# Layer 1: attention unrolled over two PSUM sets, the shared network inside the routing, the choice in two parts, rows stored multiplied by their scores

### What does this kernel compute?

```python
# layer 1, attention: one head over all 256 columns, 77 keys
qp = q @ Wq + bq; kp = k @ Wk + bk; vp = v @ Wv + bv
attn = softmax(einsum('bqe,bke->bqk', qp, kp) / sqrt(256))
x = x + einsum('bqk,bke->bqe', attn, vp)          # q = layernorm(x)
# layer 1, experts
xt = layernorm(x).reshape(-1, 256)
scores = softmax(xt @ gate_w.T)
top_scores, sel = top_k(scores, 2)
routed_in = xt[token_idx] * top_scores_sorted[:, None]   # sorted by expert
for e in range(8):
    h = silu(xe @ w1[e]) * (xe @ w3[e])
    out_routed = out_routed + where(m, h @ w2[e], 0.0)
out = (silu(xt @ w1s[0]) * (xt @ w3s[0])) @ w2s[0]        # shared network
out = out.at[token_idx].add(out_routed)
x = x + out
```

### What does the change do?

In layer 1 each engine's loop over groups becomes an unrolled list. Attention uses PSUM banks 0 to 2 for even groups and 3 to 5 for odd ones, the router banks 6 and 7. ScalarE makes the first normalisation (`centred`), with two more small GpSimd operations for its bias; VectorE makes two of the four additions of expert rows where it made one. The normalised rows of all groups and their transposes are kept, and the shared network of groups 1 to 3 runs after the choice or between the routing's steps. `choose` runs on tiles 0 to 11 and then on 12 to 15, in both layers. The one-hot matrices are made on VectorE, a quarter at a time; GpSimd's multiplication goes, in both layers. ScalarE multiplies each normalised row by its first and by its second score, both copies are stored (`xm_d` has twice the rows), and the gather reads the copy that it needs: the scores no longer go through the inversion, and the scaling after the gather goes.

```diff
-        xm_d = nc.dram_tensor("xm_d", [NT * P, D], f32).ap()
+        xm_d = nc.dram_tensor("xm_d", [TOP * NT * P, D], f32).ap()
...
+        xnb = sb("xnb", [P, NT, D])
+        tb_hi = sb("tb_hi", [P, NG, KC, GW], f32r)
...
+        def shared_weights(w):
+            return w[:, G0:NB0, :].rearrange("p b n -> p (b n)")[:, 0:3 * KC * D].rearrange("p (w c n) -> p w c n", w=3, c=KC)
+        ws_hi, ws_lo = shared_weights(w_hi), shared_weights(w_lo)
+        ohb = [w[:, 0:G0, :].rearrange("p b n -> p (b n)").rearrange("p (c t q) -> p c t q", c=2, t=NT) for w in (w_lo, w_hi)]
+        tb_lo = [w_lo[:, b, :].rearrange("p (c n) -> p c n", c=KC) for b in (0, 2, 1, 3)]
+        hs_hi, hs_lo = (h[:, 2:4, :, :].rearrange("p q j n -> p q (j n)") for h in (h_hi, h_lo))
+        sgs, hfs = (wr[:, b, :].rearrange("p (c n) -> p c n", c=KC) for b in (4, 5))
+        once = [na["x"][:, :, :]] + [b[:, :, :, :].rearrange("p a b n -> p (a b) n") for b in (ye, xr)]
+        once += [sg[:, :, :].rearrange("p a (b n) -> p (a b) n", n=D)]
...
+        def chosen(k):
+            return (slice(0, NT - GT), slice(NT - GT, NT))[k]
...
+            for g in range(NG):
+                sp.wait_ge(xs_ok, g + 1)
+                sp.dma_start(rows(xm_d, g), once[g][:, :, :]).then_inc(xn_st, 16)
+                sp.dma_start(rows(xm_d, NG + g), xnb[:, g * GT:(g + 1) * GT, :]).then_inc(xn_st, 16)
...
-            def weigh_one_hots(n, r):
-                for h in range(2):
-                    pool.wait_ge(r["place"], h + 1)
-                    ts = slice(h * NT // 2, (h + 1) * NT // 2)
-                    for c in range(2):
-                        for k, val in enumerate((tok1[:, c, ts], s_hi32[:, c, ts])[:1 if n == 0 else 2]):
-                            ins = g.tensor_tensor(oha[:, c, ts, k, 0:COLS[n]], oh_a[:, c, ts, 0:COLS[n]], b_tile(val, COLS[n]), ALU.mult)
-                    ins.then_inc(r["oha"], 1)
...
+            def root_of(n, k, gr):
+                q = gr % 2
+                pool.wait_ge(n["var"], NG + gr + 1)
+                if gr >= 2:
+                    pool.wait_ge(n["xn"], NG + gr - 1)
+                alone(pool)
+                link(g.tensor_scalar(rs1[k][:, q, :], mv1[k][:, q, :, 1], EPS, None, ALU.add))
+                ins = g.tensor_tensor(rs1[k][:, q, :], rs1[k][:, q, :], mhalf[:, :], ALU.pow)
+                if k == "a":
+                    link(ins)
+                    link(g.tensor_tensor(nm1[:, q, :], mv1[k][:, q, :, 0], rs1[k][:, q, :], ALU.mult))
+                    ins = g.tensor_scalar(nm1[:, q, :], nm1[:, q, :], -1.0, None, ALU.mult)
+                ins.then_inc(n["rstd"], 1)
+            root_of(na, "a", 0)
+            root_of(na, "a", 1)
+            add_experts(2)
+            add_experts(3)
+            root_of(na, "a", 2)
+            root_of(na, "a", 3)
+            for gr in range(NG):
+                root_of(nb, "b", gr)
...
+            def centred(g):
+                act.wait_ge(na["rstd"], NG + g + 1)
+                act.wait_ge(na["mm"], KC * (NG + g))
+                for j in range(GT):
+                    ins = s.activation(na["x"][:, j, :], x_all[:, g * GT + j, :], ACT.Identity, bias=nm1[:, g % 2, j:j + 1],
+                                       scale=rs1["a"][:, g % 2, j:j + 1])
+                ins.then_inc(na["xn"], 1)
...
+            def scaled(g):
+                act.wait_ge(r1["msk"], g // (NG - 1) + 1)
+                for j in range(GT):
+                    t = g * GT + j
+                    s.activation(once[g][:, j, :], xnb[:, t, :], ACT.Copy, scale=top[:, 0, t:t + 1])
+                for j in range(GT):
+                    t = g * GT + j
+                    ins = s.activation(xnb[:, t, :], xnb[:, t, :], ACT.Copy, scale=top[:, 1, t:t + 1])
+                ins.then_inc(xs_ok, 1)
...
+            centred(0)
+            keyed_hi(0)
+            centred(1)
+            biased(0)
+            keyed_hi(1)
+            weigh(0)
+            biased(1)
+            turned_hi1(0)
+            weigh(1)
+            centred(2)
+            turned_hi1(1)
+            keyed_hi(2)
+            centred(3)
+            biased(2)
+            keyed_hi(3)
+            normed_hi(0)
+            weigh(2)
+            biased(3)
+            copy_logits1(0)
+            turned_hi1(2)
+            weigh(3)
+            turned_hi1(3)
+            normed_hi(1)
+            copy_logits1(1)
+            normed_hi(2)
+            gate_shared(0)
+            shared_hi(0)
+            copy_logits1(2)
+            exponents(r1, 0)
+            normed_hi(3)
+            copy_logits1(3)
+            exponents(r1, 1)
+            gate_shared(1)
+            scaled(0)
+            shared_hi(1)
+            scaled(1)
+            scaled(2)
+            gate_shared(2)
+            scaled(3)
...
-            def scale1(i, p):
-                act.wait_ge(f1["x_in"][p], 32 * (i + 1))
-                alone(act)
-                s.activation(xr[:, p, 0, :], xr[:, p, 0, :], ACT.Copy, scale=score[:, ds(4 * i + 2 * p, 1)]
-                             ).then_inc(x_sc[0], 1)
...
+            act.wait_ge(r1["inv"], 1)
             w1_hi(0, 0, 0)
+            shared_hi(2)
+            gate_shared(3)
             w1_hi(0, 1, 0)
...
+            def exceed(r, k):
+                ts = chosen(k)
+                link(v.tensor_reduce(mx[:, ts], lg[:, ts, :], AX.X, ALU.max))
+                sub(pr[:, ts, :], lg[:, ts, :], b_tile(mx[:, ts])).then_inc(r["sub"], 1)
+            def choose(r, k):
+                ts = chosen(k)
+                dve.wait_ge(r["exp"], k + 1)
+                link(v.tensor_reduce(mx[:, ts], pr[:, ts, :], AX.X, ALU.add))
+                link(v.reciprocal(mx[:, ts], mx[:, ts]))
+                link(v.tensor_tensor(pr[:, ts, :], pr[:, ts, :], b_tile(mx[:, ts]), ALU.mult))
+                for c in range(2):
+                    link(v.tensor_reduce(top[:, c, ts], pr[:, ts, :], AX.X, ALU.max))
+                    link(v.tensor_tensor(key[:, ts, :], pr[:, ts, :], b_tile(top[:, c, ts]), ALU.is_equal))
+                    link(v.tensor_tensor(key[:, ts, :], key[:, ts, :], rank_e[:, ts, :], ALU.mult))
+                    link(v.tensor_reduce(mx[:, ts], key[:, ts, :], AX.X, ALU.max))
+                    link(v.tensor_tensor(oh[:, c, ts, :], key[:, ts, :], b_tile(mx[:, ts]), ALU.is_equal))
+                    if c == 0:
+                        link(v.scalar_tensor_tensor(pr[:, ts, :], oh[:, 0, ts, :], -2.0, pr[:, ts, :], ALU.mult, ALU.add))
+                v.tensor_tensor(msk[:, ts, :], oh[:, 0, ts, :], oh[:, 1, ts, :], ALU.add).then_inc(r["msk"], 1)
...
+                w = COLS[n]
+                for h in range(NG):
+                    ts = slice(h * GT, (h + 1) * GT)
                     for c in range(2):
-                        ins = v.tensor_tensor(oh_a[:, c, ts, 0:COLS[n]], b_row(iota_h[:, 0:COLS[n]], NT // 2),
-                                              b_tile(sa_f[:, c, ts], COLS[n]), ALU.is_equal)
-                    ins.then_inc(r["place"], 1)
+                        ins = v.tensor_tensor(oh_a[:, c, ts, 0:w], b_row(iota_h[:, 0:w], GT), b_tile(sa_f[:, c, ts], w),
+                                              ALU.is_equal)
+                    link(ins)
+                    for c in range(2):
+                        v.tensor_tensor(oha[:, c, ts, 0:w], oh_a[:, c, ts, 0:w], b_tile(tok1[:, c, ts], w), ALU.mult)
+                    for c in range(2):
+                        ins = v.tensor_tensor(ohb[n][:, c, ts, :], b_row(iota_p[:, :], GT), b_tile(sb_f[:, c, ts], P), ALU.is_equal)
+                    ins.then_inc(r["hot"], 1)
...
+            def statistics1(n, k, g):
+                q = g % 2
+                if k == "a" and g >= 2:
+                    dve.wait_ge(x2_ok, g - 1)
+                if k == "b":
+                    dve.wait_ge(x3_ok, GT * (g + 1))
+                alone(dve)
+                if g >= 2:
+                    dve.wait_ge(n["rstd"], NG + g - 1)
+                for j in range(GT):
+                    ins = v.bn_stats(st1[k][:, q, j, :], x_all[:, g * GT + j, :])
+                link(ins)
+                for j in range(GT):
+                    ins = v.bn_aggr(mv1[k][:, q, j, :], st1[k][:, q, j, :])
+                ins.then_inc(n["var"], 1)
...
+            def residual1(g):
+                dve.wait_ge(l_exp, GT * (g + 1))
+                link(v.reciprocal(den1[:, g % 2, :], den1[:, g % 2, :]))
+                for j in range(GT):
+                    dve.wait_ge(o1_mm, GT * g + 2 * (j // 2) + 2)
+                    xt = x_all[:, g * GT + j, :]
+                    v.scalar_tensor_tensor(xt, ps[:, 3 * (g % 2) + j // 2, (j % 2) * D:(j % 2 + 1) * D],
+                                           den1[:, g % 2, j:j + 1], xt, ALU.mult, ALU.add).then_inc(x3_ok, 1)
+            def normalise1(g):
+                dve.wait_ge(nb["rstd"], NG + g + 1)
+                for j in range(GT):
+                    t = g * GT + j
```

(245 more changed lines are left out.)

431 lines of the change are left out of this document (107 added, 324 removed).

### What does the profiler show before the change?

One profiled execution on the slowest core, in us unless ns is written; L12 is line 12 of the kernel. 1 busy time (PEld: TensorE's weight loads), 2 busy tenths in 40 slices (PEclk: granted clock), 3 DMA queues, 4 the chain that ended last, 5 costly groups with the idle time before them and its releaser, 6 DMA issues.

```text
span 916.8 us, 14571 instructions
## 1 busy us (share of the span) xinstructions
PE 748.0 (82%) x5028; PEld 656.8 (72%) x5028; DVE 622.5 (68%) x1070; ACT 489.3 (53%) x820; POOL 334.3 (36%) x331
## 2 busy tenths in 40 slices
PE   3999999961599999999999999952698737988880
PEld 3566776731599998999999999941476537987870
DVE  4756544348676868878778686845797765776654
ACT  1366546310366767767677676731245315776750
POOL 7266547311222212221222322112421075777750
PEclk9999999975599999999999999995599958999995
DMA  4000000000764857757576766624000025777648
GB/s 158 1 1 0 24 1 24 24 24 32 250 210 181 287 179 257 260 203 266 198 270 225 247 225 247 204 93 145 23 24 23 24 92 163 236 242 224 202 142 292
DMA packets 52702, 135.76 MB, mean 148 GB/s; under 512 B 7009, under 2 KB 21730, under 8 KB 52642
## 3 DMA queue, kind: packets, MB, share of 16 engines
q1 hardware_dynamic: 44482, 112.68, 36.2%
q0 software_dynamic: 8160, 22.29, 7.5%
HBM read 117.52 MB, written 17.43 MB: 147 GB/s over the span
## 4 chain that ended last, share of the span: by engine, by line
PE 51%; DVE 15%; POOL 12%; issue 11%; DMA 6%; ACT 5%; SPq 1%; POOLq 0%; DVEq 0%; ACTq 0%
PE ps L310 46%; POOL p_lo L638 4%; DMA xr<-xm_d,gat 3%; DVE w_lo L1060 3%; DVE x_a L1077 2%; POOL y_d L671 2%; ACT w_hi L732 1%; POOL xr L663 1%; PE ps L1997 1%; POOL oha L656 1%; PE ps L1953 1%; POOL a_lo L617 1%; DMA h_lo<-y_d 1%; PE ps L1944 1%; DVE x_all L1564 1%
## 5 line engine op out<-in xcount | busy, mean ns | idle before, releaser
L1060 DVE TENSOR_TENSOR w_lo<-wr,w_hi 128x1024 fp32r<-128x1024 f32 (+1 forms) x190 | 219.3, 1159 | 38.1 <-ACT w_hi L732 37.4
L732 ACT ACTIVATE w_hi<-wr 128x1024 fp32r<-128x1024 f32 (+1 forms) x190 | 189.0, 999 | 41.3 <-DMA wr<-in_w 22.9
L671 POOL DMA_INDIRECT y_d<-ye,sca x85 | 94.9, 1116 | 298.2 <-ACT ye L882 272.0
L310 PE MATMUL ps<-xe_hi,w_hi 128*128 128x256 f32 x664 | 191.7, 289 | 1.5 <-DVE xe_lo L1060 1.4
L310 PE MATMUL ps<-xe_lo,w_hi 128*128 128x256 f32 x664 | 189.7, 286 | 0.0
L310 PE MATMUL ps<-xe_hi,w_lo 128*128 128x256 f32 x664 | 189.7, 286 | 0.0
L310 PEld LDWEIGHTS ps<-xe_hi,w_hi 128*128 128x128 f32 x664 | 129.3, 195 | 4.7 <-DVE xe_lo L1060 4.7
L310 PEld LDWEIGHTS ps<-xe_lo,w_hi 128*128 128x128 f32 x664 | 129.3, 195 | 0.0
L310 PEld LDWEIGHTS ps<-xe_hi,w_lo 128*128 128x128 f32 x664 | 129.1, 194 | 0.0
L310 PE MATMUL ps<-w_hi,h_hi 128*128 128x256 f32 x404 | 119.4, 296 | 3.9 <-DVE h_lo L1060 3.6
L310 PE MATMUL ps<-w_lo,h_hi 128*128 128x256 f32 x404 | 114.9, 285 | 0.0
(11 more groups left out here) (326 smaller groups left out, 1505.1 us busy)
## 6 DMA issues: line engine op xcount, KB each, us to landing
wr<-in_w SPq DMA_DIRECT2D x144, 512.0 KB, 4.1
wr<-in_w1gu SPq DMA_DIRECT2D x23, 512.0 KB, 4.9
wr<-y_d SPq DMA_DIRECT2D x12, 512.0 KB, 4.7
wr<-in_w1d SPq DMA_DIRECT2D x23, 256.0 KB
x_all<-in_x SPq DMA_DIRECT2D x4, 512.0 KB, 5.3
xn_d<-x_b SPq DMA_DIRECT2D x4, 512.0 KB, 3.0
xm_d<-x_b SPq DMA_DIRECT2D x4, 512.0 KB, 3.0
out<-x_all SPq DMA_DIRECT2D x4, 512.0 KB, 5.0
```

The lines of the kernel that those rows point to most:

```text
L310: return nc.tensor.matmul(out, w, x, start=start, stop=stop, skip_group_check=True)
L671: pool.indirect_dma_start(dst, bass.IndirectOffsetOnAxis(ap=sca[n][:, col + half:col + half + 1], axis=0), ye[:, t % 2, half, :], None).th ...
L732: return s.activation(o, i, ACT.Copy)
L1060: return v.tensor_tensor(o, a, b, ALU.subtract)
```

### How fast was the old version?

| | before |
|---|---|
| median of 3 runs | 916.46 us (915.75 to 917.95) |
| profiled execution, its own time | 918.79 us |
| its span in the trace | 916.8 us |
| mean granted TensorE clock | 0.908 |
| busy, share of the span: TensorE / VectorE / ScalarE / GpSimd | 82% / 68% / 53% / 36% |
| chain that ended last, shares: TensorE, VectorE, GpSimd, issue, DMA, ScalarE | 51%, 15%, 12%, 11%, 6%, 5% |

### What did the forecast say?

It took dependencies to bound attention, VectorE the longest, and GpSimd's indirect transfers to be near their limit in the expert loop. 916.5 - 26 - 2 - 1 - 1 = 886.5; it said 888 us, range 876 to 903.

### Did it help?

Change in run time: -1.6%.

| | before | after |
|---|---|---|
| median | 917.08 us (10 runs, 913.55 to 921.06) | 902.72 us (9 runs, 900.44 to 904.93) |
| ratio after to before | | 0.9839, 95% interval 0.982 to 0.9858 |
| span of the profiled execution | 916.8 us | 901.1 us |
| mean granted TensorE clock | 0.908 | 0.922 |

The medians differ by 14.4 us, the two profiled spans by 15.7 us.

The account below looks back on a forecast made before the run.

Parts of the forecast that it names:

- attention 26: Layer 1's attention and choice: about 78 us instead of 104, with normalisations off VectorE, shared products moved and two PSUM sets.
- placement 2: Choice to first expert tile: 2 us saved of 39, GpSimd's 10.54 us of one-hots going, VectorE making them in some 9.
- expert loop 1: Layer 1's expert loop of 125 us: 1 us net saved, with GpSimd's indirect transfers near their limit.
- layer 0 1: Layer 0's routing of 38 us: 1 us saved by a shorter choice, against a later expert list for weight loads.
- VectorE as the limit: Attention and choice: dependencies set the time, VectorE longest; about 63 us work, 4 us slowing, 10 to 13 us waiting.
- what the shared network costs once it has left attention: Behind the choice: 5 us wait before placement, about 12 us between inversion and first tile, replacing scaling and part of gather wait.
- The wait before the placement: After the choice: a gated product waits for TensorE before placement, costing 5 us.
- Group 3's output product: Expert loop: this product of the shared network enters the loop, within a net saving of 1 us.
- The scaling that left the gather: Expert loop: one 0.52 us scaling leaves each gather-to-transpose chain, within a net saving of 1 us.
- The later expert list: Layer 0's routing: the list for the weight loads comes later, within a net saving of 1 us.

### Why was the prediction right in its direction and half wrong in its size?

The forecast was 888 us, in a range of 876 to 903, from 916.5; measured were 902.72 us, just inside its upper edge. Forecast was a gain of 28.5 us, measured 14.4. The sum was attention 26, placement 2, expert loop 1 and layer 0 1; by the stages of the profiled executions they came to 22.4, -1.7, -5.4 and 1.5, and the end of the kernel, not in the sum, to -1.1. So 10.1 us are missing behind the choice and 3.6 in attention.

**Main cause of the gain: two groups of attention in flight.** Attention and choice fell from 103.45 to 81.04 us. With the issue order alone put back to one group after the other, the same instructions took 98.3 us there and the whole kernel 921.69 us, ratio 1.0043 to the kernel before: 17.3 of the 22.4 us hang on that order, and without it the change does not pay at all. In that order the granted clock of the stage was 0.67 instead of 0.74 and its 268 matmuls were busy for 61.3 us instead of 55.1, which is likely a part of the 17.3. One group's chain goes from engine to engine (scores, softmax, transposes, splits, values), and in the interleaved order the other group fills the gaps.

**The step that failed first: VectorE as the limit.** The prediction counted about 67 us of VectorE work, with its slowing beside GpSimd, plus 10 to 13 us of waiting, and expected 78 us, 26 saved. The stage took 81.0 us with VectorE busy for 57.3 and idle for 23.7, so the sum came near by luck, two errors against each other. That VectorE's load counted for little is shown twice. With one group after the other its work fell from 77.1 to 58.5 us and the stage only from 103.4 to 98.3. And the normalisation moved to ScalarE in the kernel before took 16.5 us off VectorE and 4.0 off the stage, and that kernel took 915.13 us. The Trainium skill, "Perfetto Trace Analysis", Identifying the Most-Contended Engine, has the engine with the highest occupancy optimised first; here the busiest of the elementwise engines was relieved to little effect. The Trainium skill, in the same page's section Optimization Strategy, says to find the gaps and what blocks there, and to make those dependencies start sooner; the 17.3 us agree with that.

**The step that failed most: what the shared network costs once it has left attention.** The prediction took its move behind the choice as part of attention's gain, and priced it later at 5 us before the placement, about 12 us before the first tile (in place of waits there), and next to nothing in the loop. Where it came from it had cost nearly nothing: taken out of the kernel before, the time is 912.81 us, 5.0 us less than the 917.85 us timed beside it. Taken out of the kernel after, it is 880.44 us, 22.3 us less (one run each; ten runs of the kernel before beside them lie within 2.7 us). In both, the granted clock of attention fell with it (from 0.78 to 0.60 and from 0.74 to 0.66), so these are net costs. Without the network the change would gain 32.4 us (912.81 less 880.44); with it, 17.3 us of that go back. This is where most of the expected gain went. By terms:

- The wait before the placement was foreseen at 5 us and measured 4.5. The kernel before had one of 3.0 us for the same reason, which the prediction overlooked, so that only 1.5 us were new.
- Choice to first expert tile was forecast 2 us shorter and came out 1.7 us longer (39.37 to 41.06). The index list came 6.0 us sooner, where the prediction's terms give about 2 (10.54 and three quarters of 7.08 off, 9 and 5 on). But from the list to the first expert matmul it took 19.0 us instead of 11.3, where about 12 us of matmuls were to take the place of the scaling and of a part of the gather wait. The shared network's matmuls in it took 13.81 us, of which the first 24 were issued 0.21 us apart and the last 24 0.12 us apart. TensorE had worked little before them (four times 1.9 us of the inversion's matmuls since 708.2 us), and the granted clock was 0.80 over 721.4 to 740.6 us. Before and behind them TensorE waited 2.5 and 2.3 us for VectorE's splits.
- The expert loop was forecast 1 us shorter and came out 5.4 us longer, all of it in its first tiles: 13.56 to 20.29 us up to the transposes for tile 4. Group 3's output product was in the forecast with its matmuls alone. What it did was hold VectorE: the addition of its second half stood in VectorE's list ahead of tile 0's gated product, while its matmuls stood in TensorE's list behind a whole expert tile. With the two lines of TensorE's list exchanged, this stage of the trace took 15.6 us; the kernel took 900.74 us, a gain over 902.72 that lies within the intervals.
- The scaling that left the gather was worth at most 1.3 us in the remaining 110 us of the loop. GpSimd's 75 instructions there, nearly all of them gathers and scatters, are busy for 83.8 us of the 110.3 (82.9 of 111.65 before), and 66 pauses of 0.3 us between them, in which GpSimd waited for nothing that the profile shows, add 20.1: that list, and not the way from gather to transpose, looks near its limit. No run changed it.

**Layer 0.** A gain of 1 us was forecast. The profile shows 1.5 us, but four other kernels with the same layer 0 as the kernel after reach layer 1 at 618.93 to 620.49 us, and the kernel before and its two variants at 619.99 to 620.43: no difference that these traces resolve. The later expert list was seen rightly: `eid` is written at 226.7 instead of 224.9 us, and the weights' transfer instead of the gather then ends the wait for the first tile.

**What stays open.** The end of the kernel is 1.1 us longer (29.9 instead of 28.8 us after the last gate and up products); its code does the same loads and additions, 0.8 us of it is the landing of the last results read back (8.71 instead of 7.93 us). One variant of the kernel before shows 30.3 us as well, and no run was made on it. The 5.1 us of attention's gain that the order does not explain cannot be shared out: the normalisation moved alone was worth 4.0 us in the kernel before and 4.6 in the kernel after, the whole network taken out of the kernel before 3.8, and these do not add up; the choice in two parts was not tried by itself. Nor was the interleaved order with the shared network left in attention, so it is not shown that the deferral could have been spared.

### What carries over to other kernels?

A stage in which every engine is idle a quarter of the time or more can be shortened by a second independent chain in it, where taking work off the busiest engine does little. Here the order was worth 17.3 us, and 18.6 us less VectorE work about 5. Before work is moved out of a stage to make it shorter, take it out altogether and time that: here it would have shown 5.0 us to be had from a network that cost 22.3 us in its new place. And where in-order lists are written by hand, ask for each foreign entry what it waits for: one addition of 0.69 us in front of the loop's first product cost 4.7 us of that stage in the trace.

### What did the runs show of the hardware that was not expected?

VectorE and GpSimd hold each other up, by more than the held instruction's own time. The normalisation of a group takes 1.38 us on VectorE alone, 4.87 to 5.50 us beside two additions of GpSimd in the kernel before, and 7.51 us beside three in the kernel with the normalisation put back, where it ended only with the last of them; on ScalarE it took 2.08 us, beside them as well. It goes the other way too: GpSimd's small power on 128 x 4 values took 1.04 us alone and 2.00 us while VectorE added expert rows. It reaches tiny instructions of the softmax chain as well: VectorE's 128 x 4 multiplication, 0.17 us in the kernel before, took 1.20 us in the kernel after beside one of GpSimd's additions, and 1.54 us with the order put back to one group after the other. But VectorE's split of a PSUM bank took 0.69 us in the middle of GpSimd's additions. The Trainium skill, "SBUF — State Buffer", section SBUF: two separate sides, tells of a port pair that the two engines share under an exclusive lock: a VectorE instruction in a two-port mode or, against a GpSimd instruction that reads SBUF, with two inputs in SBUF, and an instruction of GpSimd, keep each other out, whichever starts first, until it ends. The 7.51 us agree with that, and so does the untouched split, which has one of its inputs in PSUM. In which mode the normalisation ran, no trace here shows.
